# Bias products of an attention phase with 128 rows of weights in place of 3

## What was changed

The tile of the bias rows gets 128 partitions, and is filled with zeros by GpSimd before the 3 real rows are read into it; the transfer waits for that fill. The tile of 3 rows of ones goes, and the products use the tile of 128 x 128 ones that the expert positions use as well. So each bias product has 128 rows of weights, and 125 of them meet a row of zeros.

```diff
--- before.py
+++ after.py
@@ -146,8 +146,7 @@
         modT = sb("modT", [P, BATCH, 2])
         bias = sb("bias", [BROWS, 3, B_ALL // BROWS])
         bpart = sb("bpart", [BROWS, 3, B_ALL // BROWS], BF16)
-        bias3 = sb("bias3", [3, B_ALL], BF16)
-        ones3 = sb("ones3", [3, SEQ], BF16)
+        bias3 = sb("bias3", [P, B_ALL], BF16)
         ones = sb("ones", [P, P], BF16)
         tri = sb("tri", [P, P], BF16)
         power = sb("power", [P, TILES])
@@ -364,7 +363,8 @@
             sp.dma_start(wmod[:, 2 * C:6 * C], wmod_d[:, 2 * C:6 * C]).then_inc(ld_wmod, 16)
             sp.dma_start(wq[:, :], wq_d).then_inc(ld_q, 16)
             sp.wait_ge(st_bias, 16)
-            sp.dma_start(bias3[:, :], bias3_d).then_inc(ld_bias, 16)
+            sp.wait_ge(setup_pool, 2)
+            sp.dma_start(bias3[0:3, :], bias3_d).then_inc(ld_bias, 16)
             sp.dma_start(konst[:, K_TRI:K_ALL], const_d[:, K_TRI:K_ALL]).then_inc(ld_const, 16)
             load_x(2)
             sp.dma_start(wo[:, :], wo_d).then_inc(ld_o, 16)
@@ -468,7 +468,7 @@
         @block.gpsimd
         def _(pool):
             pool.memset(power[:, :], -0.5).then_inc(setup_pool, 1)
-            pool.memset(ones3[:, :], 1.0).then_inc(setup_pool, 1)
+            pool.memset(bias3[:, :], 0.0).then_inc(setup_pool, 1)
             pool.memset(ones[:, :], 1.0).then_inc(setup_pool, 1)
             pool.memset(vone[:, :, :, 0, :], 0.0).then_inc(setup_pool, 1)
             pool.memset(vone[:, :, :, 1, C:SW], 1.0).then_inc(setup_pool, 1)
@@ -1204,7 +1204,7 @@
 
             def spread_bias(out, cols):
 
-                pe.matmul(out, ones3[:, 0:P], bias3[:, cols].unsqueeze(1).to_broadcast([3, TPB, cols.stop - cols.start]),
+                pe.matmul(out, ones[:, :], bias3[:, cols].unsqueeze(1).to_broadcast([P, TPB, cols.stop - cols.start]),
                           start=True, stop=False)
 
             def project(out, q, cols):
```

## The program it belongs to

```python
q = phi(apply_rope(heads(x @ Wq + bq)))
k = phi(apply_rope(heads(x @ Wk + bk)))
v = heads(x @ Wv + bv)
g = heads(jax.nn.sigmoid(x @ Wg + bg))
...
def step(carry, inp):          # over chunks of 64 tokens
    S, Z = carry
    qc, kc, vc, gc = inp
    S = S + jnp.einsum('bhtd,bhte->bhde', kc, vc)
    Z = Z + kc.sum(axis=2)
    num = jnp.einsum('bhtd,bhde->bhte', qc, S)
    den = jnp.einsum('bhtd,bhd->bht', qc, Z)[..., None] + 1e-06
    return ((S, Z), gc * (num / den))
...
return out @ Wo + bo
```

## Baseline

| | |
|---|---|
| median of 3 runs | 323.73 us |
| profiled execution, its own time | 325.26 us |
| its span | 323.3 us |
| TensorE products busy | 287.0 us (89%), 1726 of them |
| TensorE weight loads busy | 213.7 us (66%), beside the products |
| VectorE busy | 230.2 us (71%) |
| ScalarE busy | 173.4 us (54%) |
| GpSimd busy | 155.1 us (48%) |
| mean granted TensorE clock | 0.958 |

### Profiler output for the unedited kernel

The page is one execution under the profiler, slowest core; times in us unless marked ns, Lnnn a source line. Parts: engine busy times, 40 slices in busy tenths (PEclk is TensorE's granted clock), DMA queues, the critical chain, the costliest instruction groups (busy, mean ns, idle before and its releaser), DMA issues.

```text
span 323.3 us, 6013 instructions
## 1 busy us (share of the span) xinstructions
PE 287.0 (89%) x1726; PEld 213.7 (66%) x1726; DVE 230.2 (71%) x826; ACT 173.4 (54%) x521; POOL 155.1 (48%) x166
## 2 busy tenths in 40 slices
PE   2699989798999999965997999999999869999994
PEld 1265666566666666643675788888978657777683
DVE  4989899989998989766406656465687796564543
ACT  3457868677778787533041643343231756766451
POOL 3221108685878585858720555455667432521000
PEclk9869999999999999995798999999999997999999
DMA  6979966732334331101344333345113435121112
GB/s 167 287 186 218 229 149 184 220 132 105 121 118 141 125 140 34 43 27 52 92 91 140 94 105 104 114 139 149 45 44 117 162 87 159 52 65 32 34 32 65
DMA packets 43269, 37.19 MB, mean 115 GB/s; under 512 B 4386, under 2 KB 38710, under 8 KB 43238
## 3 DMA queue, kind: packets, MB, share of 16 engines
q1 hardware_dynamic: 35398, 28.15, 32.1%
q0 software_dynamic: 3328, 6.54, 6.1%
q10 hardware_dynamic: 4512, 2.13, 2.3%
HBM read 20.89 MB, written 16.33 MB: 115 GB/s over the span
## 4 chain that ended last, share of the span: by engine, by line
PE 55%; DVE 22%; issue 10%; POOL 6%; DMA 3%; ACT 3%; DVEq 0%; SPq 0%; POOLq 0%; ACTq 0%
PE ps L1365 10%; PE ps L1377 9%; PE ps L1456 9%; PE ps L1448 7%; PE ps L1213 5%; POOL slots L490 3%; PE ps L1281 2%; PE ps L1207 2%; PE ps L1343 2%; PE ps L1218 2%; DVE gnum L938 2%; DVE qab L960 2%; DVE topi L826 2%; DMA xs<-slots 2%; PE ps L1438 1%
## 5 line engine op out<-in xcount | busy, mean ns | idle before, releaser
L490 POOL DMA_INDIRECT slots<-xa,row_u x64 | 65.7, 1026 | 38.2 <-DVE row_u L859 22.5
L554 POOL DMA_INDIRECT pairs<-ys,slot_tok x40 | 42.0, 1049 | 43.2 <-issue 24.6
L670 ACT ACTIVATE hid<-ps,bcol 128x384 f32<-128x384 f32 x64 | 30.4, 523 | 54.0 <-PE ps L1365 53.3
L1365 PE MATMUL ps<-xeT,w 128*128 128x256 f32 (+1 forms) x128 | 40.3, 450 | 1.6 <-DVE xeT L1027 1.6
L1377 PEld LDWEIGHTS ps<-w,hid 128*128 128x128 f32 x320 | 39.2, 192 | 3.2 <-issue 2.1
L1377 PE MATMUL ps<-w,hid 128*128 128x128 f32 x320 | 39.6, 275 | 1.3 <-ACT hid L670 0.7
L1456 PEld LDWEIGHTS ps<-f,hid 128*128 128x128 f32 x256 | 32.9, 196 | 10.3 <-issue 4.8
L1456 PE MATMUL ps<-f,hid 128*128 128x128 f32 x256 | 34.2, 281 | 0.9 <-ACT hid L705 0.9
L1448 PE MATMUL ps<-hT,f 128*128 128x256 f32 (+1 forms) x88 | 32.7, 485 | 0.7 <-ACT hT L689 0.7
L1365 PEld LDWEIGHTS ps<-xeT,w 128*128 128x128 f32 x128 | 23.6, 199 | 11.5 <-issue 2.8
L705 ACT ACTIVATE hid<-ps,vec 128x256 f32<-128x256 f32 (+1 forms) x44 | 23.5, 562 | 10.7 <-PE ps L1448 10.7
(11 more groups left out here) (169 smaller groups left out, 607.7 us busy)
## 6 DMA issues: line engine op xcount, KB each, us to landing
w<-in_w SPq DMA_DIRECT2D x16, 256.0 KB, 4.2
pairs<-res SPq DMA_DIRECT2D x8, 512.0 KB, 4.0
slots<-empty SPq DMA_DIRECT2D x9, 330.0 KB, 7.8
xs<-slots SPq DMA_DIRECT2D x8, 330.0 KB, 4.3
ac<-pairs SPq DMA_DIRECT2D x5, 512.0 KB, 4.0
rows<-mod_rows SPq DMA_DIRECT2D x14, 128.0 KB, 3.2
x<-in_x SPq DMA_DIRECT2D x3, 512.0 KB, 5.9
ac<-pairs SPq DMA_DIRECT2D x6, 256.0 KB, 2.7
```

The lines of the kernel that those rows point to most:

```text
L490: pool.indirect_dma_start(slot_d[:, :], bass.IndirectOffsetOnAxis(row_u[:, t, k:k + 1], 0), xa[:, t, :], None, bounds_check=SLOTS - 1, oob ...
L554: pool.indirect_dma_start(pair_d[:, :], bass.IndirectOffsetOnAxis(slot_tok[q][:, t:t + 1], 0), ys[q][:, t, :], None, bounds_check=TOPK * T ...
L670: act.activation(hid[:, q, k, a:b], ps[:, 2 + 2 * (k % 2) + i, 0:b - a], ACT.Gelu, bias=bcol[:, q, k:k + 1]).then_inc(gelu_ok, 1)
L1365: pe.matmul(ps[:, 2 + 2 * (k % 2) + i, 0:b - a], w1[:, q, P * k:P * k + P], xeT[:, q, a:b], start=True, stop=True).then_inc(up_mm, 1)
```

## On the chip

Faster: a run takes 1.4% less time than it did.

The kernel became faster by 1.4%: 319.75 us (median of 4, 319.15 to 320.59) against 324.03 us (median of 4, one run more than in the table above), a ratio of 0.9863 with a 95% interval of 0.9831 to 0.9896. Between the medians that is 4.3 us, and the result is outside the forecast range of 322.4 to 324.6 us.

What follows compares the result with a forecast made beforehand. The prediction took TensorE to bound the attention steps. Its terms, at most 0.19 us of longer weight loads and a start with room, summed to 0 to +0.2 us: 323.8 us, range 322.4 to 324.6.

Steps and rivals of the forecast that it cites:

- a change in a bias product would be paid in full, about 16 times: Attention steps: TensorE bounds them and the chain of waits runs through both bias groups, 0.21 and 0.43 us ahead of projections.
- The bias product streams the same columns: Bias products: 256 or 512 columns with 3 or 128 rows, so 275 ns (narrow) and 374 ns (wide) stay.
- The weight load is the only part that sees the rows: Bias products' weight loads: 92 ns becomes 96 ns, 4 ns on 48 loads, 0.19 us at most.
- The longer fill and the later transfer have room: Kernel start: GpSimd's fills end at most 0.3 us later, and the transfer issued at 7.18 us finds the fill done.
- the clock at the start: First step: fuller products might raise the granted clock from 0.50 at 14.45 us, giving 321.2 us; given little chance.

## Looking back

### Why the prediction was wrong

The main cause of the measured gain: a product with few rows of weights (3 and 64 were tried), between products of 128 rows, cuts the overlap of weight loads with running products on both its sides. Each spell of 3-row bias products cost TensorE 0.10 to 0.11 us ahead of it and 0.19 to 0.20 us behind it. There were two spells per batch, together 0.59 us. From 66 us to the end of attention one batch in two had them on the chain of waits, and a cycle of two batches went from 15.56 to 14.97 us. Eight such cycles would be 4.7 us; the measured lead is 3.9 us where the scatters into the expert slots end (163.25 us before, 159.31 us after), and 4.3 us between the medians. With 65 rows in place of 128 the kernel took 320.3 us, with 64 rows 323.1 us, with everything changed but the rows 323.7 us.

Point by point:

- *In one attention step of 15.6 us TensorE's products are busy for 14.8 us, so a change in a bias product would be paid in full, about 16 times.* TensorE is the busiest engine there, but 15.6 us is a cycle of two batches, and only one of the two has its bias products on the chain; in the other it runs over VectorE. So of what 16 batches save (16 x 0.59 = 9.4 us) less than half arrives at the end.
- *The bias product streams the same columns, so its own duration stays.* Right: between 60 and 135 us 275 ns before and 271 ns after for the narrow form, 374 and 378 ns for the wide one.
- *The weight load is the only part that sees the rows, 4 ns on each of 48 loads, 0.19 us at most.* This is the step that failed. The duration was right, 97 ns against 92. But the sum priced a load by its length, and put at nothing where it lies: it took for granted that this is the same in both kernels. Before the change neither the bias product's load nor the 190 ns load of the projection behind it lay under the product before; after the change both do. The trace before had it in plain sight: the load and the product of the bias (L1207) both start at 101.50 us, those of the projection behind (L1213) both at 101.93 us, and the loader's row shows 0.32 us of idle time put down to "issue". After the change the loads start 0.25 and 0.21 us ahead of their products. And the wide form, with 256 columns more than the narrow one, takes 99 ns more (374 against 275 ns), so by estimate the pair's 768 columns account for 3 x 99 ns = 0.30 us; after the change it takes 0.32 to 0.33 us on the chain. Before, it stood there for 0.43 us. The 0.13 us over the estimate was there to be asked about.
- *The loss behind the bias product lies in lines that the diff doesn't touch.* The prediction never looked there. Two thirds of the gain, 0.39 of 0.59 us per batch, are in the projections: 1.51 to 1.31 us and 0.64 to 0.45 us.
- *The longer fill and the later transfer have room.* Right. The fill took 0.53 us under a bound of 0.57 us, and with the fill and 3-row products the time was that of before, ratio 0.9999 (0.9967 to 1.0032).
- *The strongest rival was the clock at the start, worth 2.5 us.* Its direction was that of the result, its mechanism wasn't. The granted clock over 14 to 21 us was 0.52 before and 0.76 after. But a kernel with 128 rows in the first batch's key, value and gate biases alone, which ran the first query projection at full pace (379 ns per product in place of 634), took 324.1 us, and the kernel with 65 rows, which ran it at 610 ns per product, took 320.3 us. VectorE is busy 5.8 of those 7 us, and TensorE at full pace waits 1.29 us for it. The first step is 0.7 us shorter than before in both, and not 2.5 us.

What is lost is shown by two further runs. One parted the two neighbouring bias products of a batch, so that the same products had one more spell: TensorE's part of the step grew from 1.94 to 2.23 us and the time to 325.95 us, ratio 1.0066 (1.0037 to 1.0096). The other put the pair ahead of a product with a 142 ns load in place of one with 190 ns: 0.15 us were lost behind it in place of 0.20 us. So the loss behind the spell is the next load, laid open, with some 0.01 us beside it. The loss ahead of it, 0.10 to 0.11 us, is by its size the bias product's own load of 92 ns; that load was not varied.

Where the border lies was the author's guess ahead of the runs, and they bear it out: it stands between 64 and 65 rows, with 323.1 against 320.3 us. In the trace with 64 rows the loads start with their products, as before the change: at 101.62 us both for the bias, at 102.04 and 102.05 us for the projection behind it. What the array does there, and why at this count of rows, was not shown; the traces show only the loads.

One thing is particular to the two profiled runs: their spans differ by 5.4 us (323.3 and 317.9), a microsecond more than the medians. The lead of 3.9 us at the end of the scatters becomes larger in the experts, where the run before had a granted clock of 0.69 from 175 to 180 us and the run after 1.00. The durations bear this clock out: twelve products of L1365 stand on the chain for 5.16 us there, where four take 1.08 us at full pace.

### What to carry to other kernels

Compare the row counts of neighbouring products, not only their durations. A contraction of 3 or 64 rows between full ones cost about one load ahead (0.10 to 0.11 us) and one behind (0.19 to 0.20 us, with loads of 190 ns), and filling it up with zeros to 65 or 128 rows cost nothing that showed (its load went from 92 to 97 ns), with the weights and the zeros made once at the start; otherwise put all short products side by side, since the price was per spell: one spell more took 0.29 us. The neighbours here were all fp32 with loads of 142 to 190 ns; what shorter ones would lose was not tried. Look in the timeline for a weight load that starts together with its own product, and for idle time of the loader put down to "issue" in a stretch where TensorE bounds the kernel. Then count how many of these stand on the chain of waits: here about half did. And check the clock by the duration of a product whose full-pace length is known, not by the clock row alone.

### What was not expected of the hardware

- The border lies between 64 and 65 rows and is sharp: the pair of bias products and the eight projections behind it take 0.43 + 1.51 us with 3 and with 64 rows, and 0.33 + 1.31 us with 65 and with 128.
- The row of the granted clock can disagree with the products' durations. In the run with 64 rows it says 1.00 from 12 to 22 us, while the products of 256 columns take 634 ns until 20.2 us, as in the kernel before, where it says 0.50; from 60 to 135 us, where it says 1.00, they take 380 ns.
- The pace of the first steps varied between kernels and hardly moved the time: a first query projection at 379 ns per product and one at 610 ns had the next batch's bias pair start 8.63 and 8.61 us after the same activation.
- Open: the products of L1281, with 64 columns of weights, also show their loads starting with the product, with idle time of the loader ahead. In the kernel before the first waits for VectorE's qphi at 87.69 us, but in the run with the key projection put between the two bias products it has 0.33 us put down to "issue" at 105.23 us, load and product both. The load behind them, 128 columns again (L1290), starts with its product too, at 88.33 us in the kernel before, behind 0.20 us of "issue". A column count may have a like price; that was not tried.
